# A retention kernel with its queries projected and rotated feature-major instead of token-major

**Profile.** The page is one execution under the profiler, slowest core; times in us unless marked ns, Lnnn a source line. Parts: engine busy times, 40 slices in busy tenths (PEclk is TensorE's granted clock), DMA queues, the critical chain, the costliest instruction groups (busy, mean ns, idle before and its releaser), DMA issues.

```text
span 1828.7 us, 38858 instructions
## 1 busy us (share of the span) xinstructions
PE 1744.2 (95%) x12988; PEld 1564.6 (86%) x12988; DVE 1377.3 (75%) x3295; ACT 726.0 (40%) x1376; POOL 736.6 (40%) x678
## 2 busy tenths in 40 slices
PE   6799999999999999999999999999999999999988
PEld 3688888888888888888888888988888988888877
DVE  3787777777787787777777777777778778777752
ACT  1244434344433344433334443434444334443333
POOL 2444443444443344444344444344444334444320
PEclk9799999999999999999999999999999999999999
DMA  6000000000000000000000000000000000000032
GB/s 205 4 5 11 12 12 9 7 12 7 12 12 9 11 7 7 12 12 11 9 7 12 7 12 12 9 11 7 7 12 12 10 10 7 7 12 12 9 113 80
DMA packets 37460, 34.40 MB, mean 19 GB/s; under 512 B 10112, under 2 KB 33088, under 8 KB 36992
## 3 DMA queue, kind: packets, MB, share of 16 engines
q1 hardware_dynamic: 33344, 29.94, 5.5%
q0 software_dynamic: 4096, 4.20, 1.0%
HBM read 21.24 MB, written 12.88 MB: 19 GB/s over the span
## 4 chain that ended last, share of the span: by engine, by line
PE 77%; DVE 13%; issue 5%; ACT 4%; DMA 1%; POOL 0%; DVEq 0%; ACTq 0%; POOLq 0%
PE resid L852 14%; PE resid L818 7%; PE ring L787 6%; PE ring L840 5%; PE ring L799 5%; PE ring L777 5%; PE ring L734 5%; PE ring L766 4%; PE ring L735 4%; PE ring L803 3%; PE ring L842 3%; ACT x L598 3%; PE ring L829 3%; DVE x_split L1023 3%; DVE rot_c L1067 3%
## 5 line engine op out<-in xcount | busy, mean ns | idle before, releaser
L482 POOL TENSOR_TENSOR kq<-rot_c,rot_s 128x512 f32<-128x512 f32 x384 | 488.6, 1276 | 614.1 <-DVE rot_s L1069 614.0
L1067 DVE TENSOR_TENSOR rot_c<-ring,cos_t 128x512 f32<-128x512 f32 x384 | 262.9, 685 | 58.0 <-PE ring L735 56.5
L852 PE MATMUL resid<-fc,hid 128*128 128x192 f32 x1536 | 278.0, 330 | 0.0
L572 ACT ACTIVATE kq_t<-ring 128x512 f32<-128x512 f32 x384 | 203.6, 604 | 156.1 <-PE ring L766 156.1
L1069 DVE TENSOR_TENSOR rot_s<-ring,sin_t 128x512 f32<-128x512 f32 x384 | 260.5, 678 | 0.0
L852 PEld LDWEIGHTS resid<-fc,hid 128*128 128x128 f32 x1536 | 248.7, 190 | 8.2 <-issue 5.3
L612 ACT ACTIVATE hid<-ring,fc_b 128x512 f32<-128x512 f32 x192 | 132.2, 689 | 247.6 <-PE ring L842 247.6
L787 PE MATMUL ring<-kq_t 128*128 128x128 f32 x1536 | 190.8, 278 | 0.0
L787 PEld LDWEIGHTS ring<-kq_t 128*128 128x128 f32 x1536 | 186.1, 193 | 5.5
L766 PE MATMUL ring<-ident,kq 128*128 128x128 f32 x1536 | 188.0, 276 | 1.9 <-POOL kq L482 1.9
L766 PEld LDWEIGHTS ring<-ident,kq 128*128 128x128 f32 x1536 | 176.8, 144 | 11.1 <-POOL kq L482 2.8
(11 more groups left out here) (130 smaller groups left out, 2878.3 us busy)
## 6 DMA issues: line engine op xcount, KB each, us to landing
out<-res SPq DMA_DIRECT2D x32, 192.0 KB, 2.0
sin_t<-in_sin_t SPq DMA_DIRECT2D x1, 3072.0 KB, 18.4
out<-res SPq DMA_DIRECT2D x32, 96.0 KB
sin_t<-in_ain_t SPq DMA_DIRECT2D x8, 384.0 KB, 6.1
out<-res SPq DMA_DIRECT2D x32, 91.5 KB
emb<-in_table,ids POOLq DMA_INDIRECT x128, 2.4
kq<-in_aout_t SPq DMA_DIRECT2D x3, 576.0 KB, 5.6
cos_t<-in_cos_t SPq DMA_DIRECT2D x1, 1536.0 KB, 11.7
```

What stands on the lines that cost most here:

```text
L482: nc.gpsimd.tensor_tensor(kq[:, p, t, :, :].rearrange("p g d -> p (g d)"), rot_c[:, n % 3, :], rot_s[:, n % 3, :], ALU.add).then_inc(s_rot, 1)
L852: last = mm(hb[t // 2][:, (t % 2) * D:(t % 2 + 1) * D], hid[:, m, t * P:(t + 1) * P], fc2[:, m, :], start=False, stop=m == NF - 1, skip_gr ...
L1067: V.tensor_tensor(rot_c[:, n % 3, :].rearrange("p (g s d) -> p g s d", g=4, s=2), src, cos_t[:, t, p, :, :].unsqueeze(2).broadcast_to([P, ...
```

**Old kernel.**

| | before |
|---|---|
| time, median of 3 (range) | 1836.4 us (1833.61 to 1838.58) |
| the profiled execution | 1830.58 us, span 1828.7 us |
| TensorE matmul busy | 1744.2 us (95%), 12988 instructions |
| TensorE weight load busy | 1564.6 us (86%) |
| VectorE busy | 1377.3 us (75%), 3295 instructions |
| ScalarE busy | 726.0 us (40%), 1376 instructions |
| GpSimd busy | 736.6 us (40%), 678 instructions |
| mean granted TensorE clock | 0.989 |
| the transposes of keys and queries | 1536, 188.0 us busy |
| the sine products on VectorE | 384, mean 678 ns |
| the copies of turned keys and queries on ScalarE | 384, mean 604 ns |

**Reference program.**

```python
Q = (x @ Wq).reshape(B, T, H, DQK)      # H = 6, DQK = 128
K = (x @ Wk).reshape(B, T, H, DQK)
V = (x @ Wv).reshape(B, T, H, DV)       # DV = 64
Q = _xpos(Q, 1.0)                       # x1, x2: the halves of the 128 features
K = _xpos(K, -1.0)                      # concat([x1*cos - x2*sin, x1*sin + x2*cos]) * decay
scores = jnp.einsum('bihd,bjhd->bhij', Q, K) * DQK ** (-0.5)
scores = scores * _decay_mask(T)[None]
out = jnp.einsum('bhij,bjhv->bihv', scores, V)
```

**Patch.** Keys stay token-major: a bank now takes two token tiles of a pair's two key heads, in four products of 256 columns (high and low part for each tile) where one tile took two of 512. Queries are projected with the weights as the stationary side, so a bank holds one head's 128 features by 512 tokens. For them VectorE makes one cosine product of 128 lanes and two sine products of 64 lanes that swap the halves of the partitions, and GpSimd writes the sum straight into `q_t`. Only keys are transposed and copied. The query tables are loaded token-major, then turned by TensorE and copied by ScalarE at setup. The ring has 54 jobs where it had 60.

```diff
-    turned = [[("kq_t_ready", 4 * p + j, 4 * NP, 0) for j in range(4)] for p in range(NP)]
+    turned = [[("k_t_ready", 2 * p + j, 2 * NP, 0) for j in range(2)] for p in range(NP)]
...
-        cos_t = sb("cos_t", [P, NT, NP, 4, HALF])
-        sin_t = sb("sin_t", [P, NT, NP, 4, DK])
+        cos_k = sb("cos_k", [P, NP, NT, 2, HALF])
+        sin_k = sb("sin_k", [P, NP, NT, 2, DK])
+        cos_q = sb("cos_q", [P, NP, 2, T])
+        sin_q = sb("sin_q", [P, NP, 2, T])
...
-        kq = sb("kq", [P, NP, NT, 4, DK])
+        kr = sb("kr", [P, NP, NT, 2, DK])
+        q_t = sb("q_t", [P, NP, 2, T])
         v = sb("v", [P, NT, VC])
         gate = sb("gate", [P, NP, T])
-        kq_t = sb("kq_t", [P, 2, 4, T])
+        k_t = sb("k_t", [P, 2, 2, T])
...
+        FILLS = 3
+        SPARE = [k for k in range(RING) if k not in {job(name, index) % RING for name, index in (
+            ("emb_t_ready", 0), ("emb_t_ready", 1), ("ln1_steps", 1), ("ln1_steps", 3), ("norm_t_ready", 0))}]
...
-            load(cos_t[:, :, :, :, :], a["cos_t"], s_tables)
-            load(sin_t[:, :, :, :, :], a["sin_t"], s_tables)
+            for p in range(NP):
+                load(cos_q[:, p, 0, :].rearrange("q (t f) -> q t f", t=NT), a["cos_t"][:, :, p, 2:4, :].rearrange("q t g d -> q t (g d)"),
+                     s_tabq[p])
+                for j in range(2):
+                    load(sin_q[:, p, j, :].rearrange("q (t d) -> q t d", t=NT), a["sin_t"][:, :, p, 2 + j, :], s_tabq[p])
+            for p in range(NP):
+                load(cos_k[:, p, :, :, :].rearrange("q t g d -> q t (g d)"), a["cos_t"][:, :, p, 0:2, :].rearrange("q t g d -> q t (g d)"),
+                     s_tabk)
+                load(sin_k[:, p, :, :, :].rearrange("q t g d -> q t (g d)"), a["sin_t"][:, :, p, 0:2, :].rearrange("q t g d -> q t (g d)"),
+                     s_tabk)
...
+            def rotate(i, p, e):
+                n = NE * p + e
+                pool.wait_ge(s_rotm, NE * NP * i + n + 1)
+                if e == 0 and later(i):
                     pool.wait_ge(s_kv, NP * (i - 1) + p + 1)
-                nc.gpsimd.tensor_tensor(kq[:, p, t, :, :].rearrange("p g d -> p (g d)"), rot_c[:, n % 3, :],
-                                        rot_s[:, n % 3, :], ALU.add).then_inc(s_rot, 1)
+                if e == 2 and later(i):
+                    pool.wait_ge(s_o, NP * (i - 1) + p + 1)
+                o = kr[:, p, 2 * e:2 * e + 2, :, :].rearrange("p t g d -> p (t g d)") if e < 2 else q_t[:, p, e - 2, :]
+                nc.gpsimd.tensor_tensor(o, rot_c[:, n % 3, :], rot_s[:, n % 3, :], ALU.add).then_inc(s_rot, 1)
...
+            def table_evac(q):
+                p, k = q // FILLS, q % FILLS
+                src = bank[SPARE[q % len(SPARE)]]
+                act.wait_ge(s_tabT, q + 1)
+                if k == 0:
+                    for e in (0, 1):
+                        for half in (0, 1):
+                            last = nc.scalar.activation(cos_q[half * HALF:(half + 1) * HALF, p, e, :],
+                                                        src[e * HALF:(e + 1) * HALF, :], ACT.Copy)
+                else:
+                    nc.scalar.activation(sin_q[0:HALF, p, k - 1, :], src[HALF:DK, :], ACT.Copy)
+                    last = nc.scalar.activation(sin_q[HALF:DK, p, k - 1, :], src[0:HALF, :], ACT.Copy)
+                last.then_inc(s_tab, 1)
...
+            def keys_evac(i, p):
                 if p == 2:
-                    act.wait_ge(s_o, NP * i + 1)
+                    act.wait_ge(s_score, 2 * NP * i + 2)
                 elif later(i):
-                    act.wait_ge(s_o, NP * i - (0 if p == 0 else 1))
-                for j in parts:
-                    act.wait_ge(s_T, 12 * i + 4 * p + j + 1)
-                    nc.scalar.activation(kq_t[:, p % 2, j, :], bank_of("kq_t_ready", 4 * p + j)[:, :], ACT.Copy)\
-                        .then_inc(s_t, 1)
+                    act.wait_ge(s_score, 2 * NP * i - (0 if p == 0 else 2))
+                for j in range(2):
+                    act.wait_ge(s_T, 2 * NP * i + 2 * p + j + 1)
+                    nc.scalar.activation(k_t[:, p % 2, j, :], bank_of("k_t_ready", 2 * p + j)[:, :], ACT.Copy).then_inc(s_t, 1)
...
+            def turn_tables(fills):
+                for q in fills:
+                    p, k = q // FILLS, q % FILLS
+                    if k == 0:
+                        pe.wait_ge(s_tabq[p], N_TABLES)
+                    if q >= len(SPARE):
+                        pe.wait_ge(s_tab, q - len(SPARE) + 1)
+                    source = cos_q[:, p, 0, :] if k == 0 else sin_q[:, p, k - 1, :]
+                    for t in range(NT):
+                        at = slice(t * P, (t + 1) * P)
+                        last = nc.tensor.transpose(bank[SPARE[q % len(SPARE)]][:, at], source[:, at], ident[:, :])
+                    last.then_inc(s_tabT, 1)
+            def project(i, p, e, turn=0):
+                if p == 0 and e == 0:
                     pe.wait_ge(s_normt, i + 1)
-                tok = norm_t[:, t * P:(t + 1) * P]
-                o = take(pe, i - turn, "rotary_products", NT * p + t)
-                mm(o[:, :], tok, w_hi[:, p * PC:(p + 1) * PC], start=True, stop=False)
-                mm(o[:, :], tok, w_lo[:, p * PC:(p + 1) * PC], start=False, stop=True).then_inc(s_proj, 1)
+                o = take(pe, i - turn, "rotary_products", NE * p + e)
+                if e < 2:
+                    keys = slice(p * PC, p * PC + KC)
+                    for k in range(2):
+                        tok = norm_t[:, (2 * e + k) * P:(2 * e + k + 1) * P]
+                        part = o[:, k * KC:(k + 1) * KC]
+                        mm(part, tok, w_hi[:, keys], start=True, stop=False)
+                        last = mm(part, tok, w_lo[:, keys], start=False, stop=True)
+                else:
+                    at = slice(p * PC + e * DK, p * PC + (e + 1) * DK)
+                    mm(o[:, :], w_hi[:, at], norm_t[:, :], start=True, stop=False)
+                    last = mm(o[:, :], w_lo[:, at], norm_t[:, :], start=False, stop=True)
+                last.then_inc(s_proj, 1)
...
-            def turn_pair(i, p):
-                pe.wait_ge(s_rot, NT * NP * i + NT * (p + 1))
-                for j in range(4):
-                    o = take(pe, i, "kq_t_ready", 4 * p + j)
+            def turn_keys(i, p):
+                pe.wait_ge(s_rot, NE * NP * i + NE * p + 2)
+                for j in range(2):
+                    o = take(pe, i, "k_t_ready", 2 * p + j)
                     for t in range(NT):
-                        last = nc.tensor.transpose(o[:, t * P:(t + 1) * P], kq[:, p, t, 2 * (j % 2) + j // 2, :], ident[:, :])
+                        last = nc.tensor.transpose(o[:, t * P:(t + 1) * P], kr[:, p, t, j, :], ident[:, :])
                     last.then_inc(s_T, 1)
...
-                pe.wait_ge(s_t, 12 * i + 4 * p + 2 * j + 2)
+                pe.wait_ge(s_t, 2 * NP * i + 2 * p + j + 1)
+                pe.wait_ge(s_rot, NE * NP * i + NE * p + 3 + j)
                 o = take(pe, i, "probs_ready", 2 * p + j)
                 for c in range(NT):
                     at = slice(c * P, (c + 1) * P)
-                    last = mm(o[:, at], kq_t[:, p % 2, 2 * j, at], kq_t[:, p % 2, 2 * j + 1, at], start=True, stop=True)
+                    last = mm(o[:, at], k_t[:, p % 2, j, at], q_t[:, p, j, at], start=True, stop=True)
...
-                                      kq_t[:, p % 2, 2 * j + 1, at], start=False, stop=True)
+                                      q_t[:, p, j, at], start=False, stop=True)
...
+                if n >= 1:
+                    turn_tables(range(2 * n - 2, min(2 * n, FILLS * NP)))
             pe.wait_ge(s_set_dve, SET_W)
-            for t in range(NT):
-                project(0, 0, t, NEXT)
+            pe.wait_ge(s_tab, FILLS * NP)
+            for e in range(NE):
+                project(0, 0, e, NEXT)
...
-            def rotary(i, p, t):
-                n = NT * p + t
+            def rotary(i, p, e):
+                n = NE * p + e
                 if n >= 3 or later(i):
-                    dve.wait_ge(s_rot, NT * NP * i + n - 2)
-                dve.wait_ge(s_proj, NT * NP * i + n + 1)
-                src = bank_of("rotary_products", n)[:, :].rearrange("p (g s d) -> p g s d", g=4, s=2)
-                V.tensor_tensor(rot_c[:, n % 3, :].rearrange("p (g s d) -> p g s d", g=4, s=2), src,
-                                cos_t[:, t, p, :, :].unsqueeze(2).broadcast_to([P, 4, 2, HALF]), ALU.mult)
-                V.tensor_tensor(rot_s[:, n % 3, :].rearrange("p (g s d) -> p g s d", g=4, s=2), src[:, :, ::-1, :],
-                                sin_t[:, t, p, :, :].rearrange("p g (s d) -> p g s d", s=2), ALU.mult)\
-                    .then_inc(s_rotm, 1)
+                    dve.wait_ge(s_rot, NE * NP * i + n - 2)
+                src = bank_of("rotary_products", n)
+                if e < 2:
```

(121 more changed lines are left out.)

4 lines of the change are left out of this document (removed).

**Outcome.** New time over old: 0.983, so faster.

The kernel took 1804.8 us (median of 4, 1803.14 to 1807.78) against 1836.8 us for the kernel before in the same rounds: a ratio of 0.983, 95% interval 0.981 to 0.985, 32 us faster.

What follows compares the result with a forecast made beforehand. TensorE was taken as the bound. Pair gains of 2.3 us less 0.3 us gave 2.0 us per sequence, 64 us in 32; 1836 - 64 + 10 us of setup = 1782 us, range 1756 to 1812.

Steps and rivals of the forecast that it cites:

- What bounds the kernel: Whole kernel: TensorE bounds it, busy 584.3 of 600 us; shortening its list shortens the time while VectorE keeps up.
- the removed transposes: TensorE, 8 of 16 transposes gone in each of three pairs: 24 transposes, 2.6 us per sequence.
- The keys' narrower projections: TensorE, keys' 512-column products become twice as many of 256: some 0.25 us more per sequence.
- Pairs 0 and 1: TensorE's path per sequence: pair 0 keeps 0.35 of 0.87 us; pair 1 gains 1.2 us, gate-product wait largely gone.
- the later channel statistics: Pair 1's path: they cost 0.4 us, already taken off its gain of 1.2 us.
- Pair 2: Pair 2's part of the path in each sequence: a gain of 0.75 us.
- enough slack: VectorE goes from about 42 to 46 us per sequence of some 52, still below TensorE.
- a query rotation: VectorE, sine product becomes two instructions: one more product of 0.60 us each, six more are 3.6 us per sequence.
- The setup: Before the sequences: 36 more transposes, 24 half-height copies and loads in small pieces, partly hidden, plus 10 us.
- The strongest way to a slower kernel: VectorE becomes the bound: 3.6 us added against 2.4 us saved per sequence, about 1880 us; slower had chance 0.06.

**Why the prediction was right in direction and 23 us too low.**

The main cause of the measured gain: TensorE, which sets the pace, has half of its transposes of keys and queries less. With all of them put back the new kernel took 1854.2 us in place of 1804.8 us, 49 us more, and more than the 1836 us of the kernel before. A second gain of about the same size (57 us between two kernels that both have all transposes and the split products, see the last point) comes with the rest of the change, above all with waits that the new order of the PSUM banks' ring and the earlier start of the transposes avoid; in the kernel before, the wait behind the gate product alone was 0.83 us of every sequence. The main reason why the kernel is only 32 us faster: the 64-lane sine products lengthen VectorE's queue, and they alone cost 77 us in the new kernel (1727.6 us with one 128-lane product in their place, which leaves the swap of the halves out) and 76 us in the old one (1911.0 us with such products added). Without them, and so without the swap, the change is worth 108 us.

- **What bounds the kernel.** The prediction took TensorE as the bound and the removed transposes as 2.6 us per sequence. The price held: sixteen took 1.9 us, and eight take 1.04 us with the overlap. The bound held in most stretches, but in two of them TensorE now waits for VectorE, 0.33 us at pair 0's moments of the group norm and 1.45 us at pair 2's. So the transposes put back cost 1.5 us per sequence and not 2.6 us.
- **The keys' narrower projections.** They were given 0.25 us per sequence (0.3 us in the sum) and cost nothing that the timeline shows. Four products of 256 columns, from 1007.22 to 1007.69 us, take 0.47 us, and two of 512 columns took 0.46 us (1019.87 to 1020.33 us). The busy times suggest otherwise, and mislead: the rotations' projections were busy for 174.1 + 152.2 = 326.3 us before and sum to 376.7 us in the groups of the kernel after (line, operation, shapes, count, busy us and mean ns of one):

```profile
L787 PE MATMUL ring<-w_hi,norm_t 128*128 128x256 f32 x384 | 111.0, 311 | 4.8 <-issue 4.8
...
L788 PE MATMUL ring<-w_lo,norm_t 128*128 128x256 f32 x384 | 101.1, 284 | 0.0
L791 PE MATMUL ring<-norm_t,w_hi 128*128 128x512 f32 x192 | 88.3, 460 | 0.0
L792 PE MATMUL ring<-norm_t,w_lo 128*128 128x512 f32 x192 | 76.3, 398 | 0.0
```

  A 256-column product is 0.28 us long but starts 0.12 us after the one ahead. The Trainium skill, "Trainium Kernel Development and Optimization", section "Performance Expectations", calls matmul busy time a bad metric of how close a kernel is to roofline, because matmuls are pipelined; the trace agrees, with 50 us more busy time and the same pace.
- **Pairs 0 and 1.** The prediction kept 0.35 us of pair 0 and 1.2 us of pair 1, since VectorE's part ahead of the turning of x2 stays and the ring's order removes a wait for the gate product. Measured from mark to mark they gained 0.67 and 1.05 us: 1.72 us where 1.55 us was told. The wait of 0.83 us behind the gate product went as told, and the later channel statistics, which were given 0.4 us, cost a wait of 0.33 us.
- **Pair 2, the step that failed.** The prediction gave it a gain of 0.75 us per sequence, holding that VectorE kept enough slack. It lost 0.70 us, and the difference is the new wait of 1.45 us at the product of pair 2's moments. Two things were missed. First, a query rotation was sized at 0.60 us more than before and costs 0.92 us more (2.12 against 1.20 us), because three starts in each lose their overlap. Second, four such rotations, 3.7 us more, stand in VectorE's queue between pair 1's scores and pair 2's channel statistics. Before, VectorE was idle for 0.94 us just ahead of these statistics; after, it was not idle there at all, and TensorE waited. Moving only the last of these rotations behind all of pair 2's steps on VectorE took that wait away and the kernel to 1779.3 us, 25 us faster with the same work, so the place in the queue made most of the loss; 0.5 us came back as a longer wait for the split x2. Moving it behind the statistics and moments alone moved the wait to the residual product and took 1827.4 us.
- **The setup.** It was given 10 us. Up to the first projection it took 4.7 us in the profiled executions (33.82 us became 38.50 us), but this start varied by some 4 us between executions with the same new setup, so the term is neither confirmed nor refuted.
- **The sum.** 1782 us was forecast, from 2.0 us per sequence less 10 us of setup. With 1.0 us in each of 31 sequences and 4.7 us of setup, 26 us of gain, the two profiled executions agree (1830.6 and 1803.1 us, 27 us apart); the medians are 32 us apart. That 1804.8 us lies inside the stated range, which reached to 1812 us, is in part luck: the wait missed at pair 2 is 1.45 us in 31 sequences, 45 us, and the charge of 0.3 us for the narrower projections, the low estimate for pairs 0 and 1, the high one for the setup and the spread of the runs gave half of it back. The gain is 1.7%, and the prediction had given a chance of 0.03 to a change of less than 2%.
- **The strongest way to a slower kernel** was VectorE becoming the bound. It did so at pair 2's moments, with the 1.45 us, and to a small part at pair 0's and at the split x2 (0.7 us where it was 0.5 us), and not in the other stretches. How near this was is shown by the old kernel with split products alone: 1911.0 us. What kept the new one away from it are the removed transposes, 49 us, and the rest of the change, 57 us by the comparison of the two kernels that have all transposes and split products (1854.2 us in the new form, 1911.0 us in the old one). Of these 57 us the timelines show two thirds, about 1.2 us per sequence, where the old ring waits behind the gate product, and one third, about 0.6 us, where the old form waits for a pair's last rotation; neither was tried alone.

**What to carry to other kernels.**

An engine that is busy for 75% is not free: the added products on VectorE cost the old kernel 76 us. Follow its queue from one thing that the bound engine waits for to the next, and compare what is added in each stretch with the idle time of that stretch; a small step that the bound engine needs soon belongs ahead of long products that it needs later. Halving the lanes of a product saves no time (0.69 us with 64 lanes, 0.68 us with 128) and doubles its count: before a layout is turned to save work on one engine, price the swap of halves on the engine that has to make it. A wait that is only moved is seen by looking for the next place where it can land, as the residual product shows.

**What the runs showed of the hardware that I had not expected.**

VectorE's products of 128 lanes by 512 elements that follow each other start 0.60 us apart though each is 0.68 us long. A product that begins on other lanes than the instruction ahead of it starts about 0.70 us after it, and so does what follows on the first lanes again. There are three such starts in the rotation with crossed halves (0.70, 0.69, 0.73 us), two when each half stays on its lanes and the lower one comes last (0.70, 0.71, then 0.60 us), and none with one product of 128 lanes (0.60, 0.60 us). The Trainium skill, "VectorE: DVE Perf Modes", section "Two Vector instructions with no wait between them", has a rule for this: an instruction is held until every earlier one has finished when one of its inputs, or its output, starts in another group of 32 partitions than the last one in that memory. By that rule the three forms have three, two and no held starts, and the traces agree in all three. One held start costs about 0.1 us here; the crossed form has 6 x 3 of them per sequence.
